# First attention, last unit: the logarithms of the weights are added by VectorE instead of by TensorE

**Trace summary.** How to read it: one execution, slowest core, us unless ns; L and a number is a source line. 1 busy time by engine, 2 the same in 40 slices (tenths; PEclk the granted TensorE clock), 3 DMA queues, 4 the chain that set the end, 5 groups by cost and what they waited for, 6 DMA issues and landing times. The chain is left out here.

```text
span 1048.3 us, 18106 instructions
## 1 busy us (share of the span) xinstructions
PE 888.4 (85%) x6388; PEld 606.9 (58%) x6388; DVE 636.2 (61%) x1768; ACT 464.0 (44%) x1119; POOL 519.9 (50%) x504
## 2 busy tenths in 40 slices
PE   5689899999999986668998999986999994599992
PEld 3123333333334574645666889985886674488982
DVE  5887787778782466675886557782006566543334
ACT  5235565666557634261114747764433221132220
POOL 3646988898898733632233335654100001266651
PEclk9658999999999999686997889997999997699997
DMA  6800111011000000010000000302000000376664
GB/s 192 254 1 2 32 32 31 2 32 32 3 1 3 1 17 8 16 42 1 2 2 1 22 12 21 139 2 81 1 1 1 1 21 21 120 218 210 209 216 131
DMA packets 38751, 55.78 MB, mean 53 GB/s; under 512 B 7066, under 2 KB 26146, under 8 KB 38534
## 3 DMA queue, kind: packets, MB, share of 16 engines
q1 hardware_dynamic: 36154, 49.50, 16.0%
q0 software_dynamic: 2496, 5.12, 1.7%
q10 hardware_dynamic: 12, 0.01, 0.0%
HBM read 43.47 MB, written 10.94 MB: 52 GB/s over the span
## 5 line engine op out<-in xcount | busy, mean ns | idle before, releaser
L515 POOL TENSOR_TENSOR arena<-arena 128x1024 f32<-128x1024 f32 (+3 forms) x100 | 195.4, 1991 | 30.6 <-ACT arena L714 30.6
L799 DVE CUSTOM_DVE_ANT_0 ps<-ps,arena 128x512 f32<-128x512 f32 (+3 forms) x256 | 148.8, 641 | 39.7 <-PE ps L581 39.0
L714 ACT ACTIVATE arena<-ps 128x512 f32<-128x512 f32 (+3 forms) x320 | 137.2, 490 | 79.4 <-PE ps L612 51.4
L581 PE MATMUL ps<-arena 48*128 48x512 bf16 (+3 forms) x384 | 103.8, 367 | 25.6 <-DVE arena L799 13.4
L156 POOL TENSOR_SCALAR vareps<-meanvar 128x4 f32<-128x4 f32 x32 | 8.2, 256 | 173.8 <-DVE meanvar L103 172.6
L581 PEld LDWEIGHTS ps<-arena 48*128 48x128 bf16 x384 | 28.3, 95 | 92.2 <-DVE arena L799 52.4
L2280 PE MATMUL ps<-arena 128*128 128x128 f32 x624 | 77.4, 278 | 0.0
L2280 PEld LDWEIGHTS ps<-arena 128*128 128x128 f32 x624 | 74.0, 195 | 0.0
L604 PE MATMUL ps<-arena 51*128 51x512 bf16 (+3 forms) x384 | 73.5, 341 | 0.6 <-ACT arena L727 0.2
L633 PE MATMUL ps<-arena 128*9 128x512 f32 (+3 forms) x640 | 66.1, 488 | 0.6 <-POOL arena L515 0.4
L515 POOL TENSOR_TENSOR xnT<-xnT,arena 128x1024 f32<-128x1024 f32 (+1 forms) x28 | 52.6, 1899 | 27.1 <-ACT xnT L714 27.1
(11 more groups left out here) (349 smaller groups left out, 2063.0 us busy)
## 6 DMA issues: line engine op xcount, KB each, us to landing
arena<-in_L_ffn_w SPq DMA_DIRECT2D x39, 512.0 KB, 3.9
arena<-scratch SPq DMA_DIRECT2D x32, 192.0 KB, 4.0
arena<-in_L_ffn_w SPq DMA_DIRECT2D x16, 256.0 KB, 3.7
scratch<-arena SPq DMA_DIRECT2D x12, 256.0 KB, 3.0
arena<-expert_rows SPq DMA_DIRECT2D x8, 256.0 KB, 4.8
scratch<-arena SPq DMA_DIRECT2D x4, 384.0 KB, 3.2
scratch<-arena SPq DMA_DIRECT2D x12, 128.0 KB, 2.9
x<-in_x SPq DMA_DIRECT2D x4, 256.0 KB, 4.4
```

Of the source, the lines that this page charges most:

```text
L515: nc.gpsimd.tensor_tensor(e, e, weight[:, at:at + k].unsqueeze(1).broadcast_to([P, 2, k]), ALU.mult).then_inc(weighed, 1)
L581: nc.tensor.matmul(m.ps[:, (2 * k + e) % MAX_BANKS, 0:wd], qs[rows, u % BUFS, pair, i * P:(i + 1) * P], ks[rows, u % BUFS, pair, first:fir ...
L714: nc.scalar.activation(probs(g)[:, 2 * p + e, 0:wd], m.ps[:, BANK[h, e], 0:wd], ACT.Exp, scale=SCALE).then_inc(exps, 1)
L799: nc.vector.tensor_tensor_reduce(out=scores, in0=scores, in1=before[:, 0:wd], scale=-1.0, scalar=negrest[:, h, i:i + 1] if i < TPC else 3e ...
```

**Old kernel.**

- median of 3 executions: 1056.6 us (1056.46 to 1058.58)
- profiled execution, its time: 1050.06 us
- profiled execution, its span: 1048.3 us
- TensorE busy over the span: 888.4 us (85%)
- VectorE busy: 636.2 us (61%)
- ScalarE busy: 464.0 us (44%)
- GpSimd busy: 519.9 us (50%)
- mean granted TensorE clock: 0.908 of full speed

**Computes.**

```python
mask = jnp.where(delta > 0, -ALPHA * log_d, 0)      # log_d = log(delta + 1), delta = how far apart
mask = jnp.where(delta < 0, -jnp.inf, mask)
scores = jnp.einsum('bhqd,bhkd->bhqk', q, k) * scaling + mask
attn = jax.nn.softmax(scores, axis=-1)
out = jnp.einsum('bhqk,bhkd->bhqd', attn, v)
```

**Patch.** For the halves of the last unit that GpSimd does not weigh, VectorE adds the logarithms to the scores in PSUM, at the half's own place in VectorE's order of work; TensorE leaves its four matmuls out, and ScalarE waits for the sum. Since the logarithms are now read up to the last unit, the two buffers that later take the transposed outputs change places.

```diff
-    oT = [a[:, n * CH:(n + 1) * CH] for a in (logw, masked) for n in range(S // CH)]
+    oT = [a[:, n * CH:(n + 1) * CH] for a in (masked, logw) for n in range(S // CH)]
...
+    logged = sem("l0a_logged")
...
+    LOG = [h for h in range(UNITS * HALVES) if h not in BY_POOL]
+
+    BY_VECTOR = [h for h in LOG if h >= (UNITS - 1) * HALVES]
...
-            with_log = h not in BY_POOL
+            with_log = h not in BY_POOL and h not in BY_VECTOR
...
             for e in range(2):
-                act.wait_ge(s_mm, 2 * h + e + 1)
+                if h in BY_VECTOR:
+                    act.wait_ge(logged, 2 * BY_VECTOR.index(h) + e + 1)
+                else:
+                    act.wait_ge(s_mm, 2 * h + e + 1)
...
+        def add_log(u, at):
+            n, p = at
+            h, wd, off = u * HALVES + 2 * n + p, width(n), weight_at(n)
+            for e in range(2 if h in BY_VECTOR else 0):
+                dve.wait_ge(log_steps, 5)
+                dve.wait_ge(s_mm, 2 * h + e + 1)
+                scores = m.ps[:, BANK[h, e], 0:wd]
+                nc.vector.tensor_tensor(scores, scores, logw[:, off:off + wd], ALU.add).then_inc(logged, 1)
...
-        do = {"max": maximum, "split": split_maxima, "divide": divide, "add": add, "normalise": lambda _, c: following.normalise(dve, c)}
+        do = {"max": maximum, "exp": add_log, "split": split_maxima, "divide": divide, "add": add, "normalise": lambda _, c: following.normalise(dve, c)}
```

More of the change, by code:

```diff
@@ L847, in l0_attn @@
                 (num_turned, QC * UNITS), (rec_set, QC * UNITS), (o_set, QC * UNITS), (o_turned, NC), (oT_set, NC), (y_mm, NC), (v_ones, 2),
-                (cleared, 1), (nsplit, 3 * UNITS), (tails_in, 16 * 2 * BUFS), (log_steps, 7)]
+                (cleared, 1), (logged, 2 * len(BY_VECTOR)), (nsplit, 3 * UNITS), (tails_in, 16 * 2 * BUFS), (log_steps, 7)]
     m.spent += [(stack_in[n], STACK * len(range(n, UNITS, BUFS))) for n in range(BUFS)]
```

**Estimate beforehand.** The prediction took GpSimd's multiplications to set the pace in the last unit. A 2.9 us hole plus 1.5 us of slowed clock minus 0.3 us saved made about 4 us longer: 1060.6 us, range 1056.0 to 1065.0 us.

**Effect.** New time over old: 1.0063, so slower.

| | before | after |
|---|---|---|
| median | 1056.6 us | 1065.1 us |
| runs behind it, lowest to highest | 21, 1049.23 to 1062.35 us | 21, 1056.13 to 1072.06 us |
| ratio to before, 95% interval | | 1.0063, 1.0042 to 1.0084 |
| profiled execution, its time | 1050.06 us | 1066.04 us |
| profiled execution, its span | 1048.3 us | 1064.2 us |

The account below looks back on a forecast made before the run.

Parts of the forecast that it names:

- GpSimd and not TensorE sets the pace in the last unit: Last unit: GpSimd's multiplications run almost without a gap, so hardly 0.3 us of the saved TensorE work reaches the end.
- the TensorE work saved: Last unit: four matmuls left out for each of eleven halves, estimated at 8.5 us of TensorE work in all.
- the normalisation is let through one instruction for each multiplication: Last unit, VectorE's second normalisation: four instructions seem let through one per GpSimd multiplication, 8.81 us beside 8.79 us.
- GpSimd would run dry after three multiplications for 2.9 us: Last unit: GpSimd runs dry at about 347.3 us until ScalarE delivers half 11 at about 350.1, a 2.9 us hole.
- TensorE would stand still for 8 us and come back at half its clock: Last unit: full score banks stop TensorE some 8 us from 340 us; slowed work afterwards adds an estimated 1.5 us.
- The rival that no gap opens: Last unit: the normalisation gets through sooner, no hole opens, 0.3 us gained: 1056.3 us; no chance of its own stated.
- the chain of waits: Last unit: half 10's exponential waits for VectorE's add behind the second normalisation; half 11, GpSimd's fourth, comes behind that.

**Why the prediction was right about the wait and short of its size.**

The main cause of the loss is a dependence. In the last unit the logarithms for half 10 and later (a half is two heads of one block of scores) are added by VectorE behind two normalisations, and those get through only one instruction for each of GpSimd's multiplications. In the traced execution the last unit grew by 7.7 us (36.8 to 44.5), of which 6.7 us are gaps in GpSimd's multiplications; the whole kernel lost 0.63% (0.42 to 0.84%), some 6.7 us. With the normalisations moved behind the last add, and everything else of the change kept (the adds on VectorE, the matmuls left out, the buffers exchanged), the kernel took 0.9999 of the time before (0.9963 to 1.0034) and the gaps were gone. With the wait put in and no matmul saved it took 1.0094 of it (1.0055 to 1.0133), with the same first gap in GpSimd's multiplications of 3.67 us.

- That GpSimd and not TensorE sets the pace in the last unit, so that the TensorE work saved (estimated at 8.5 us) brings next to nothing: this held. The estimate itself does not follow from its working: the eleven halves hold 3456 columns, at 1.13 us for 512 of them 7.6 us, while the trace of the kernel before, read half by half, has about 9.2 us of these matmuls. Nothing hangs on it, as the saving entered the sum with 0.3 us only. From its first multiplication to the end of its last GpSimd took 29.4 us before, and 29.2 us in the changed kernel with the normalisations last. In that kernel the saving is all there, and the unit is 37.8 us long, not shorter than the 36.8 us before.

- That the normalisation is let through one instruction for each multiplication: this held. Before the change the first normalisation, four instructions ahead of the multiplications, took 1.11 us, and the second, four instructions beside four multiplications, took 8.81 us. After it, three instructions were held for the length of three multiplications, and the other five ran within 1.4 us once GpSimd had run dry (353.43 to 354.80 us). VectorE's timeline before, and after from the third held instruction on:

```profile
338.93 1.11 DVE L110 TENSOR_SCALAR xn<-x,meanvar,rstd 128x128 f32<-128x128 f32 x4 [1.62 <-POOL rstd L159]
```

```profile
351.15 3.66 DVE L110 TENSOR_SCALAR xn<-x,meanvar,rstd 128x128 f32<-128x128 f32 x6
```

The Trainium skill says the same in "SBUF — State Buffer", section "Who interferes with whom": VectorE and GpSimd share a pair of SBUF ports, a `tensor_scalar` can need both of VectorE's pairs, and whoever issues first holds the shared one for the whole instruction. By that rule the trace agrees in 8.81 against 1.11 us. The same section says that an instruction with at most one input in SBUF, outside the two-port modes, does not contend; the trace agrees here too: the adds, with one input in PSUM, took 0.62 us each for 512 columns (2.49 us for four) while GpSimd multiplied.

- That GpSimd would run dry after three multiplications for 2.9 us: the place was right, the size was 3.67 us. The step that was short: the forecast took the first normalisation as done by then and one instruction of the second as left. GpSimd had the reciprocal roots for the first normalisation ready at 345.11 us, but VectorE was kept by half 8's add until 346.87 us, so both normalisations ran into the multiplications that began at 346.48 us and five instructions were left. The add had waited for half 8's scores, and TensorE came to these late: the eight products ahead of them took 1.90 us with the clock at 0.50, against 1.04 us before. This is read from the traces; no run holds the clock up there. From TensorE's timeline, before and after:

```profile
336.62 1.04 PE L633 MATMUL ps<-xnT,arena 128*9 128x512 f32 x8
```

```profile
343.03 1.90 PE L637 MATMUL ps<-xnT,arena 128*9 128x512 f32 x8
```

- That TensorE would stand still for 8 us and come back at half its clock, worth 1.5 us: it stood still for 5.9 us, and the clock was at 0.50 from 354 to 362 us. Two further gaps in GpSimd's queue followed, of 0.22 and 2.83 us. With the standstill filled by 24 matmuls whose result is never read, the clock stayed at 1.00 there and only 0.76 us of the two was left: the clock behind the standstill cost 2.3 us, and the 0.76 us stay with the wait. A further 1.0 us was lost behind the last multiplication, where the clock was at 0.50 again; the forecast had no term for that. It is not the standstill's: with the normalisations moved behind the last add no wait of TensorE in the unit was longer than 0.9 us, and 1.1 us was lost there all the same. Why the clock fell there stays open. Predicted sum of the unit: about 4 us; measured: 7.7 us in the trace.

- The rival that no gap opens did not come about. Another one had more in it than the forecast gave it: a TensorE with fewer matmuls is granted less clock. With the matmuls of the logarithms left out of the kernel before and nothing else changed, the unit grew by 1.7 us (36.8 to 38.5), with the clock at 0.50 to 0.56 in three places where it had been at 1.00. That kernel as a whole took 1.0060 of the time before (1.0028 to 1.0092), more than its last unit shows. Where the rest lies stays open; the kernel with the normalisations moved behind the last add has the same saving and showed none of it, within an interval that allows up to 0.3%.

The predicted 1060.6 us lie 4.5 us under the measured median of 1065.1 us, close to the upper end of the range that was given (1065.0 us); by the ratio the loss was 6.7 us where 4 were forecast. The direction and the chain of waits were borne out. The sum was short in each of its parts: 4.4 us for the wait where 2.9 were forecast, of which 3.67 are the first gap, with five instructions of the normalisations left and not one, and 0.76 a later gap that the forecast did not have; 2.3 us for the clock behind the standstill where 1.5 were forecast; and 1.0 us behind the last multiplication where nothing was.

**What to carry to other kernels.**

Work that is moved to an engine because it has idle time inherits all that stands ahead of it in that engine's order. An instruction that is slow today without anyone waiting (8.81 us for 1.11 us of work) becomes a wait of every engine as soon as something on the path is queued behind it, so look in the trace for the stretched instructions of the receiving engine and place the new work ahead of them. And before TensorE is relieved, ask which engine sets the pace of the stage: here GpSimd did, and some 9 us of saved matmuls showed no gain even with the wait taken away.

**What the runs showed of the hardware.**

TensorE's granted clock fell in this stage in all the kernels with a lighter or a waiting TensorE, and not in the two traces with its work and waits as before the change. In the changed kernel it went to 0.50 at 339 us, after an almost full stretch: busy 1.79 of 2 us from 336 to 338 us, at 1.00. Windows of the kernel after:

```profile
336.00:338.00 2.00, 1.79 (x13) 0.53 (x13) 1.30 (x8) 1.88 (x4) 2.00 (x2) 1.00 0.00 0
338.00:340.00 2.00, 1.82 (x12) 0.37 (x12) 1.83 (x4) 1.80 (x4) 2.00 (x2) 0.69 0.00 0
```

Those were scores and products with the values, whose weights are 51 by 128 and 128 by 9 in the timeline; the matmuls of the logarithms, with weights of 128 by 128, which used to stand between them, were gone. Whether that is why the clock fell was not tested. The kernel before had a stretch with as little as 0.82 of 2 us busy and kept 1.00:

```profile
334.00:336.00 2.00, 0.82 (x4) 0.13 (x4) 0.00 (x0) 1.97 (x5) 2.00 (x2) 1.00 0.00 0
```

The Trainium skill puts it so in "TensorE: Matmul & The Clock Gate", section "What's actually happening": the throttled clock is the default and activity releases it. The traces agree where TensorE stood still (1.00 before and 0.50 behind the 5.9 us, and 1.00 throughout with the standstill filled); busy time alone does not tell here where else the clock goes.

The clock also goes with the spread between executions: the profiled executions of the kernels reached the last unit at 328.06 to 335.51 us on the same work, and the two that got there first had no window of 10 us below 1.00 from 90 us up to the last unit; the other five had at least two.
